# Diagonal groups issued by SyncE, and an item gather that leaves out empty list places

## The diff under test

SyncE now issues the diagonal groups, on the queue of the matrix: group 0 ahead of x's first group, and each later one just ahead of the next group of x; the rest of the diagonal follows the last group directly. ScalarE issues none. For the gather of `item`, the index is now the entry's code minus 1 without the clamp at 0, so that an empty place holds an index beyond the bound, and the indirect DMA is given `bounds_check=N - 1, oob_is_err=False`, by which such places are left out. The buffers G are set to zero once at the start. The gather of values and all of layer 2 keep the clamped column.

```diff
--- before.py
+++ after.py
@@ -301,7 +301,7 @@
             for i in range(NT + lag):
                 body(i // ring, i % ring)
 
-        NZERO = 11 + RING
+        NZERO = 11 + 2 * RING
         NCONST = 6
         NCST2 = 4
 
@@ -325,15 +325,28 @@
             sp.dma_start(bias2[1:2, 0:D], b_user.rearrange("(a n) -> a n", a=1)).then_inc(s_w, 16)
             load(0, 1, P)
 
+            diag_view = adj_flat[0:(NFULL * P - 1) * (N + 1) + 1:N + 1, :].rearrange("(t p) o -> p (t o)", p=P)
+
+            def load_diag(g):
+                t0, t1 = g * XT, min((g + 1) * XT, NFULL)
+                sp.dma_start(diag[:, t0:t1], diag_view[:, t0:t1],
+                             allow_slow_non_contiguous=True).then_inc(s_diag[g % 2], 16)
+                if g == XG - 1:
+                    tail_view = adj_flat[NFULL * P * (N + 1):(N - 1) * (N + 1) + 1:N + 1, :]
+                    sp.dma_start(diag[0:REST, NFULL:NT], tail_view,
+                                 allow_slow_non_contiguous=True).then_inc(s_diag[g % 2], 16)
+
             def load_x(g):
                 t0, t1 = g * XT, min((g + 1) * XT, NFULL)
                 sp.dma_start(xall[:, t0:t1, :],
                              x[t0 * P:t1 * P, :].rearrange("(b p) d -> p b d", p=P)).then_inc(s_x[g % 2], 16)
 
+            load_diag(0)
             load_x(0)
             for t in range(2, NFULL):
                 load(t // 2, t % 2, t * P)
                 if t % XT == 2 and t // XT + 1 < XG:
+                    load_diag(t // XT + 1)
                     load_x(t // XT + 1)
             sp.dma_start(xall[0:REST, NFULL, :], x[NFULL * P:N, :]).then_inc(s_x[(XG - 1) % 2], 16)
             load(PAIRS, 0, NFULL * P, REST)
@@ -397,6 +410,7 @@
             pool.memset(ring_step[:, :], RING * P * N).then_inc(s_zero, 1)
             for b in range(RING):
                 pool.memset(tile_base[b][:, :], b * P * N).then_inc(s_zero, 1)
+                pool.memset(G[b][:, :, :], 0.0).then_inc(s_zero, 1)
             pool.iota(iota_i[:, :], [[1, NE]], base=0, channel_multiplier=0).then_inc(s_zero, 1)
             pool.wait_ge(s_zero, NZERO)
             pool.affine_select(out=ident[:, :], in_=ident[:, :], compare_op=ALU.not_equal, fill=1.0,
@@ -432,8 +446,8 @@
                                                 ).then_inc(s_vg[pp], 16)
                     for q in range(CH):
                         pool.indirect_dma_start(G[pp][:, q, :], None, item,
-                                                bass.IndirectOffsetOnAxis(ap=jix[pp][:, q:q + 1], axis=0)
-                                                ).then_inc(s_G[pp], 16)
+                                                bass.IndirectOffsetOnAxis(ap=jix[pp][:, q:q + 1], axis=0),
+                                                bounds_check=N - 1, oob_is_err=False).then_inc(s_G[pp], 16)
 
             iterations(pool, gather, LAG)
 
@@ -675,19 +689,6 @@
                                          accum_out=sgn[b][0:n, p:p + 1]).then_inc(s_sign[p], 1)
 
 
-            diag_view = adj_flat[0:(NFULL * P - 1) * (N + 1) + 1:N + 1, :].rearrange("(t p) o -> p (t o)", p=P)
-
-            def load_diag(g):
-                t0, t1 = g * XT, min((g + 1) * XT, NFULL)
-                act.dma_start(diag[:, t0:t1], diag_view[:, t0:t1],
-                              allow_slow_non_contiguous=True).then_inc(s_diag[g % 2], 16)
-
-            def load_diag_tail():
-                tail_view = adj_flat[NFULL * P * (N + 1):(N - 1) * (N + 1) + 1:N + 1, :]
-                act.dma_start(diag[0:REST, NFULL:NT], tail_view,
-                              allow_slow_non_contiguous=True).then_inc(s_diag[(XG - 1) % 2], 16)
-
-            load_diag(0)
             act.wait_ge(s_zero, NZERO)
             sign(0, 0, 0, range(PIECES))
             for i, (dst, ps_w) in enumerate(((WiT, psX), (WuT, psZ))):
@@ -731,10 +732,6 @@
                 if live(t):
                     act.wait_ge(s_y[p2], c2 + 1)
                     act.dma_start(y_dram[rows(t), :], y[p2][0:height(t), :]).then_inc(s_yst[p2], 16)
-                if live(t0) and t0 % XT == 2 and t0 // XT + 1 < XG:
-                    load_diag(t0 // XT + 1)
-                if t0 == NFULL - 8:
-                    load_diag_tail()
 
             iterations(act, body, LAG)
             act.wait_ge(s_yst[0], 16 * (PAIRS + 1))
@@ -937,7 +934,7 @@
                 nc.vector.tensor_copy(jall[:, bass.ds(t * CH, CH)], col[:, :])
 
                 dve.wait_ge(s_G[pp], 16 * CH * kk)
-                link(nc.vector.tensor_copy(jix[pp][:, :], col[:, :]))
+                link(nc.vector.tensor_scalar(jix[pp][:, :].bitcast(I32), code[:, :], -1.0, None, ALU.add))
                 entry_row = psF4[:, :, 0]
                 if height(t) < P:
 
```

## What the kernel has to compute

```python
h  = item @ W_item.T + b_item
b  = x @ W_user.T + b_user
x1 = layernorm(x + relu(adj @ h + b))              # layer 1
dinv = sum(adj, axis=1) ** -0.5
z  = (dinv[:, None] * adj * dinv[None, :]) @ x1 @ W1
out = layernorm(x1 + relu(z))                       # layer 2
```

## Where the time went without the edit

| | |
|---|---|
| median of 3 runs | 1423.23 us (1419.18 to 1426.87) |
| the profiled execution: time, span | 1422.77 us, 1421.1 us |
| busy share of the span: PE, DVE, ACT, POOL | 74%, 76%, 61%, 47% |
| moved by DMA, mean rate | 454.67 MB, 320 GB/s |
| granted TensorE clock | 0.79 |
| ends of the two layers in the trace | layer 1 to about 1130 us, then layer 2 to 1421 us |

### Profiler output for the unedited kernel

How to read it: one execution, slowest core, us unless ns; L and a number is a source line. 1 busy time by engine, 2 the same in 40 slices (tenths; PEclk the granted TensorE clock), 3 DMA queues, 4 the chain that set the end, 5 groups by cost and what they waited for, 6 DMA issues and landing times. The chain is left out here.

```text
span 1421.1 us, 21614 instructions
## 1 busy us (share of the span) xinstructions
PE 1052.7 (74%) x5297; PEld 692.3 (49%) x5297; DVE 1078.7 (76%) x5980; ACT 860.4 (61%) x1268; POOL 671.4 (47%) x914
## 2 busy tenths in 40 slices
PE   3788778868877876786876886887886866666674
PEld 1345445534545544454544553554454545556664
DVE  3578779859968986995995995997998565777775
ACT  6677677758765875865875775776876511222221
POOL 0344434434443543443542453444444338888784
PEclk9577788879877987987987887888987675776666
DMA  9999999999999999999999999999998113333332
GB/s 379 401 408 407 370 408 407 364 407 409 360 403 399 394 395 408 378 388 410 390 364 409 402 359 406 372 404 403 410 406 302 25 29 83 98 95 95 93 97 60
DMA packets 131894, 454.67 MB, mean 320 GB/s; under 512 B 34738, under 2 KB 85124, under 8 KB 91764
## 3 DMA queue, kind: packets, MB, share of 16 engines
q1 hardware_dynamic: 66932, 410.46, 72.0%
q0 software_dynamic: 20864, 27.36, 7.8%
q10 hardware_dynamic: 43968, 15.42, 4.2%
HBM read 442.92 MB, written 10.24 MB: 319 GB/s over the span
## 5 line engine op out<-in xcount | busy, mean ns | idle before, releaser
L674 ACT ACTIVATE signs<-adj_rows 128x2500 bf16<-128x2500 f32 (+1 forms) x316 | 720.3, 2279 | 84.3 <-DMA adj_rows<-in_adj_dram 76.0
L508 PE MATMUL bank<-signs,pow 128*128 128x500 bf16 (+1 forms) x1580 | 454.7, 425 | 189.8 <-ACT signs L674 188.6
L508 PEld LDWEIGHTS bank<-signs,pow 128*128 128x128 bf16 (+1 forms) x1580 | 143.0, 106 | 416.4 <-ACT signs L674 186.9
L424 POOL TENSOR_TENSOR vix<-rel,tile_base 128x3 uint32<-128x3 uint32 x79 | 15.0, 190 | 522.8 <-DVE rel L949 508.6
L430 POOL DMA_INDIRECT vraw<-in_adj_dram,vix x237 | 225.1, 950 | 74.0 <-issue 73.8
L434 POOL DMA_INDIRECT G<-in_L_gnn_item_feat_dram,jix x237 | 223.9, 945 | 72.2 <-issue 72.2
L582 PE MATMUL bank<-M,G 128*128 128x128 f32 x474 | 122.2, 386 | 82.3 <-DMA G<-y_scratch,jix 41.1
L461 POOL DMA_INDIRECT G<-y_scratch,jix x158 | 152.0, 962 | 39.9 <-issue 30.9
L582 PEld LDWEIGHTS bank<-M,G 128*128 128x128 f32 x474 | 98.6, 279 | 97.7 <-issue 70.6
L532 PEld LDWEIGHTS bank<-fields,steps_m 128*128 128x128 f32 x474 | 90.0, 261 | 87.5 <-DVE steps_m L912 74.1
L532 PE MATMUL bank<-fields,steps_m 128*128 128x18 f32 x474 | 82.9, 307 | 63.8 <-DVE steps_m L912 63.7
(11 more groups left out here) (144 smaller groups left out, 1969.4 us busy)
## 6 DMA issues: line engine op xcount, KB each, us to landing
adj_rows<-in_adj_dram SPq DMA_DIRECT2D x312, 1250.0 KB, 22.2
G<-in_L_gnn_item_feat_dram ACTq DMA_DIRECT2D x78, 64.0 KB, 8.0
y_scratch<-y ACTq DMA_DIRECT2D x78, 64.0 KB
G<-y_scratch SPq DMA_DIRECT2D x78, 64.0 KB
out_dram<-y ACTq DMA_DIRECT2D x78, 64.0 KB
feat<-in_x_dram SPq DMA_DIRECT2D x9, 512.0 KB, 20.1
vraw<-in_adj_dram,vix POOLq DMA_INDIRECT x237, 5.7
G<-in_L_gnn_item_feat_dram,jix POOLq DMA_INDIRECT x237, 6.1
```

The lines of the kernel that those rows point to most:

```text
L508: last = nc.tensor.matmul(psM[pp][:, 0:CW], pow2[0:n, blk, :], signs[p][0:n, j * CW:(j + 1) * CW], start=(blk == 0), stop=(blk == NB - 1))
L674: nc.scalar.activation(signs[p][0:n, :], adj_rows[b][0:n, p * PW:(p + 1) * PW], ACT.Sign, accum_out=sgn[b][0:n, p:p + 1]).then_inc(s_sign[ ...
```

## Expected

Layer 1 was taken as bound by data transfer, DMA engines always busy at 396 GB/s. 1423 - 17 (gather) - 3 (VectorE's waits) + 5 (diagonal) = 1408 us, in a range of 1390 to 1428 us.

## Measured

Change in run time: -1.0%.

The changed kernel takes 1408.7 us (median of 5 runs, 1406.84 to 1412.41) against 1422.9 us before: ratio 0.9899, 95% interval 0.9876 to 0.9922, so 14.2 us or 1.0% faster. The profiled execution took 1409.86 us with a span of 1408.3 us.

The account below looks back on a forecast made before the run.

Parts of the forecast that it names:

- The direction: Whole kernel: faster, from 1423 to 1408 us, with a chance of 0.62.
- the main cause: Layer 1's item gather: some 10,300 rows of empty places, 5.3 MB, no longer read, 17 us off.
- all three terms of the sum: Layer 1: gather 17 us off, VectorE's waits for y stores 3 us off, diagonal 5 us added.
- that term: Layer 1's gather: 17 us off, between 13 us at 396 GB/s and 21 us at the gather queue's 247 GB/s.
- The waits of VectorE for its y stores: Layer 1: eight waits, 87.8 us in all, removed; off the path, so counted as only 3 us off.
- The diagonal in the matrix's queue: Layer 1: in line with the matrix, 0.5 us more for each of ten groups, 5 us added.
- the strongest counter-case: Matrix's queue: each diagonal group blocks some 4 us, empty places cost most of a packet; near 1445 us; slower had 0.18.
- the mean pace of ScalarE's queue: Mixed queue q10: 4.2%, 60 us, on about 40,000 packets, so roughly 1.5 us per diagonal group, moving with the diagonal.

## Looking back

### Why the prediction was right

The forecast was 1408 us and 1408.7 us was measured. The direction and the main cause were right. That the two times agree to 0.7 us is luck: all three terms of the sum missed, on both sides.

- **Main cause: bytes that layer 1 no longer moves.** With the gather's part alone the kernel took 1410.71 us against 1424.55, which is 13.8 us of the whole 14.2. It leaves out 5.22 MB of empty places' rows (gather queue 27.36 to 22.14 MB). Layer 1 is bound by transfer, with the DMA engines busy 0.99 to 1.00 of the time before and after, at 393 to 396 GB/s; at 396 GB/s those bytes are worth 13.2 us. With no row of item gathered at all, 10.19 MB more, the time fell by 25 to 27 us more, at about the same price (2.4 to 2.7 us for a MB, against 2.64).
- **The size of that term was too large.** 17 us had been taken, halfway between 13 us (bytes at the stream's rate) and 21 us (the gather queue's share of engine time for its bytes). The first price was the right one. The queue's share did fall by 1.4 points, 20 us, but the time fell by only 14. Such a share is no price: the gather queue had 7.8% and 7.3% for the same rows in two kernels that differ only in where the diagonal is issued. What makes up the difference is not shown. That the single row 0 was read some 10,200 times is worth at most a small part: with empty places pointed at different rows the kernel took 1421.92 us, 2.6 us less than before.
- **The waits of VectorE for its y stores, 88 us in all, were counted at 3 us and showed no worth.** The reasoning (off the path, VectorE catches up) was right, and the 3 us contradicted it. With four buffers for y instead of two, and the diagonal left on ScalarE's queue, the waits vanished and the ratio was 1.0003 (0.9989 to 1.0018), which leaves them at most 1.6 us. Instead ScalarE waited 126 us for the matrix where it had waited 46.
- **The diagonal in the matrix's queue was charged 5 us and gave 3.3 us back.** This step failed in its sign. With the diagonal's move alone the kernel took 1421.27 us, ratio 0.9975 (0.9961 to 0.9989). The charge had been read from the 311 GB/s of a stretch in which x's rows passed, as if the diagonal's tiny reads would do the same. Without any diagonal the rate still falls there (258 GB/s in a stretch of 5 us), so that dip is no price for the diagonal. Leaving the diagonal out of the changed kernel saved 4.5 us in all, about half a microsecond for a group. That also refutes the strongest counter-case, which had 4 us a group, an empty place that still costs most of a packet, and 1445 us; the 13.8 us of the gather's part refute its second half. And it refutes the mean pace of ScalarE's queue, 1.5 us a group, by which the diagonal's cost had been judged: without the diagonal this queue's share fell only from 4.2% to 3.8%, which is about 6 us for all of it.
- **Why the move gives 3.3 us is left open.** The waits are excluded as the whole of it. The diagonal costs 6.6 us on ScalarE's queue and 4.5 us on SyncE's, by the kernels with the gather's change, but these two lie too near each other for a difference to be shown there. It landed in 35.5 us (median) on its own queue beside the matrix, and in 24.0 us in line with it. The Trainium skill (DMA: Bandwidth & Descriptors, section Queues, rings and completion order) states that each DMA engine takes turns between the queues that have work, a packet at a time. The longer landing beside the matrix is not against that, but no run here separates turn-taking from the position of the diagonal in time.

As gains, the forecast had 3 us too much for the gather and 3 us too much for the waits, against 8.3 us too little for the diagonal. The two parts alone add up to 17.1 us, the whole change measured 14.2 us with an interval of 11 to 18 us; so even the cancelling is known only to within some 3 us.

### What to carry to other kernels

Where the DMA engines are busy all the time, price a change by the bytes it takes away at the rate of the whole stream, not by its queue's share of engine time. This held for rows of 512 bytes; it does not hold for reads of 4 bytes, where 0.04 MB of diagonal cost 4.5 us. Give waits of an engine next to such a stream little, as long as the DMA engines stay busy through them: here 88 us of them were worth nothing that could be measured, and giving the waiting engine more buffers tests this cheaply. Padding of an indexed gather is real traffic, and an index out of bounds takes its bytes away without a change of shape. A dip of the rate belongs to whatever passes in it only when a run without that thing shows no dip.

### What the runs showed of the hardware that was not expected

A gather with the bounds check takes GpSimd 60 ns longer an instruction, also where it leaves out every row (1005 ns); the two lines are of the kernel before and after (busy us, mean ns | idle before):

```profile
L434 POOL DMA_INDIRECT G<-in_L_gnn_item_feat_dram,jix x237 | 223.9, 945 | 72.2 <-issue 72.2
```

```profile
L448 POOL DMA_INDIRECT G<-in_L_gnn_item_feat_dram,jix x237 | 238.2, 1005 | 72.2 <-issue 72.2
```

It is 14 us of GpSimd's time, which did no harm that shows here, as GpSimd is busy for only 456 us of the 1020 us from 40 to 1060 us. In a stage bound by such gathers it would be, by estimate, 6% of each.

Tiny reads were cheap for each, but not for their bytes: 10,176 packets more or less made 4.5 us, which is 4.5 x 16 / 10,176 = 7 ns of one engine's time for each (9 ns by the ratios). A left-out row of 512 bytes was worth 13.8 x 16 / 10,200 = 22 ns, so a read of 4 bytes cost about a third of a read of 512.

An issue by SyncE became long when it stands right behind a group of the diagonal. Of x's ten groups, nine took 9.6 to 20.3 us to issue in the kernel after; behind the last group of the diagonal comes its rest, and there this one took 10.4 us and x's 0.75 us. Before, x's took 0.43 to 2.57 us. Timeline of SyncE, first before, then after (start us, length us):

```profile
588.09 0.43 SPq L330 DMA_DIRECT2D feat<-in_x_dram  x1
```

```profile
578.80 0.43 SPq L332 DMA_DIRECT2D diag<-in_adj_dram  x1
579.28 16.06 SPq L341 DMA_DIRECT2D feat<-in_x_dram  x1
595.38 92.60 SPq L316 DMA_DIRECT2D adj_rows<-in_adj_dram  x32
```

SyncE can issue no matrix load for those 16 us. The loads already in the queue take about that long (24.0 us from issue to landing at the median), so the DMA engines still have work. The chain of work that ended last in the kernel after runs through these issues of x for 7.8% of the span, 110 us; yet without the diagonal, where each takes 0.43 us again but for the first (2.56 us), the kernel was only 4.5 us faster. So a share of the chain is no price either. How much of the 4.5 us is due to the held issues is not shown, and what holds them was not tried.
